# Split expert weights made during the attention tiles, and the down product in three split terms

**Profiler page.** The page is one execution under the profiler, slowest core; times in us unless marked ns, Lnnn a source line. Parts: engine busy times, 40 slices in busy tenths (PEclk is TensorE's granted clock), DMA queues, the critical chain, the costliest instruction groups (busy, mean ns, idle before and its releaser), DMA issues.

```text
span 1192.9 us, 26092 instructions
## 1 busy us (share of the span) xinstructions
PE 1129.3 (95%) x7573; PEld 1035.2 (87%) x7574; DVE 971.6 (81%) x2392; ACT 809.0 (68%) x1200; POOL 577.2 (48%) x537
## 2 busy tenths in 40 slices
PE   5989999999999999999999995299999999999997
PEld 3788999999999999999999994188888888888885
DVE  6767888889888889888888875488888888888884
ACT  4888777777777777777777741266666666666663
POOL 3514354545454554545454311446565545566553
PEclk8889999999999999999999998599999999999999
DMA  8645565555656464646555414133534555525430
GB/s 258 63 47 62 69 71 76 66 74 69 75 67 81 63 81 67 77 71 71 73 70 74 58 23 124 54 76 52 151 49 101 148 141 133 132 47 153 98 50 4
DMA packets 64005, 99.00 MB, mean 83 GB/s; under 512 B 11703, under 2 KB 38328, under 8 KB 63906
## 3 DMA queue, kind: packets, MB, share of 16 engines
q0 software_dynamic: 35824, 52.58, 35.5%
q1 hardware_dynamic: 28082, 45.19, 13.1%
HBM read 216.36 MB, written 19.10 MB: 197 GB/s over the span
## 4 chain that ended last, share of the span: by engine, by line
PE 89%; DVE 3%; DMA 3%; issue 2%; POOL 2%; ACT 2%; POOLq 0%; DVEq 0%; ACTq 0%
PE bank L1501 18%; PE bank L1236 16%; PE bank L1515 11%; PE bank L1348 10%; PE bank L1347 10%; PE bank L1349 10%; PE bank L1373 8%; PE bank L1378 4%; PE bank L1399 1%; DMA out<-ysc,cidx 1%; POOL rstd L444 1%; PE bank L1273 1%; DVE bst L837 1%; PE bank L1261 1%; DMA lists<-expert_lists,list_row 1%
## 5 line engine op out<-in xcount | busy, mean ns | idle before, releaser
L1347 PE MATMUL bank<-V,pc 128*128 128x258 f32 x1024 | 310.5, 303 | 0.0
L1348 PE MATMUL bank<-V,pc 128*128 128x258 f32 x1024 | 291.3, 284 | 0.0
L1349 PE MATMUL bank<-V,pc 128*128 128x258 f32 x1024 | 288.8, 282 | 0.0
L539 ACT ACTIVATE pc<-bank 128x512 fp32r<-128x512 f32 x256 | 153.2, 598 | 137.3 <-PE bank L1236 132.3
L1501 PE MATMUL bank<-wup,xT 128*128 128x512 f32 x948 | 241.2, 403 | 0.9 <-DVE xT L1144 0.9
L900 DVE TENSOR_TENSOR pc<-bank,pc 128x512 fp32r<-128x512 f32 x256 | 176.3, 689 | 61.7 <-ACT pc L539 57.9
L513 POOL DMA_INDIRECT out<-ysc,cidx x79 | 136.2, 1724 | 163.0 <-DMA out<-ysc,cidx 73.9
L1501 PEld LDWEIGHTS bank<-wup,xT 128*128 128x128 f32 x948 | 174.7, 191 | 36.3 <-DVE xT L1144 1.3
L429 POOL MEMSET adjb<- 128x1024 bf16 x128 | 152.0, 1188 | 104.3 <-DVE dmx L884 104.2
L1349 PEld LDWEIGHTS bank<-V,pc 128*128 128x128 f32 x1024 | 195.6, 191 | 0.0
L1348 PEld LDWEIGHTS bank<-V,pc 128*128 128x128 f32 x1024 | 195.4, 191 | 0.0
(11 more groups left out here) (163 smaller groups left out, 1701.7 us busy)
## 6 DMA issues: line engine op xcount, KB each, us to landing
wexp<-in_L_ffn_w SPq DMA_DIRECT2D x243, 512.0 KB, 8.4
adjb<-in_adj POOLq DMA_DIRECT2D x128, 256.0 KB, 6.1
token_rows<-xrow SPq DMA_DIRECT2D x32, 130.0 KB, 5.3
E<-in_x SPq DMA_DIRECT2D x8, 512.0 KB, 9.0
xin<-in_x SPq DMA_DIRECT2D x32, 128.0 KB, 5.1
out<-xin SPq DMA_DIRECT2D x32, 128.0 KB, 4.3
xg<-token_rows,gidx POOLq DMA_INDIRECT x79, 3.6
out<-ysc,cidx POOLq DMA_INDIRECT x79, 3.8
```

The costliest lines, as they stand in the source:

```text
L539: act_copy = lambda o, i: nc.scalar.activation(o, i, ACT.Copy)
L1347: mm(acc[:, 0:VW], hi, V[:, j, 0, :], start=j == 0, stop=False)
L1348: mm(acc[:, 0:VW], hi, V[:, j, 1, :], start=False, stop=False)
L1349: ins = mm(acc[:, 0:VW], lo, V[:, j, 0, :], start=False, stop=j == T - 1)
```

**Timings so far.**

| what | value |
|---|---|
| median of three runs | 1202.86 us |
| the profiled execution, its span | 1194.68 us, 1192.9 us |
| TensorE (PE) busy | 1129.3 us, 95% |
| VectorE (DVE) busy | 971.6 us, 81% |
| ScalarE (ACT) busy | 809.0 us, 68% |
| GpSimd (POOL) busy | 577.2 us, 48% |
| share of PE in the chain that ended last | 89% |
| mean granted clock of TensorE | 0.974 |

**Computes.**

```python
x = x + gnn(layernorm(x), adj, W, a, w_ih, w_hh, b_ih, b_hh)   # x 4096x256, adj 4096x4096
x = x + ffn(layernorm(x), gate_w, gate_b, w1, w2, w3)

def gnn(h, adj, ...):                 # graph attention, then a GRU cell
    Wh = h @ W
    att = softmax(where(adj > 0, leaky_relu(Wh @ a[:F] + (Wh @ a[F:]).T, 0.2), -9e15), axis=1)
    h_prime = att @ Wh
    gi, gh = h_prime @ w_ih.T + b_ih, h @ w_hh.T + b_hh
    ...                               # r, z, n; (1 - z) * n + z * h

def ffn(x, gate_w, gate_b, w1, w2, w3):   # 16 experts, top 2 of them for each token
    probs = softmax(x @ gate_w + gate_b)
    top_probs, top_idx = top_k(probs, 2)  # normalised to a sum of 1
    hidden = silu(x @ w1[e]) * (x @ w2[e])        # w1, w2: 256x512 for each expert
    return sum over the chosen e of top_prob * (hidden @ w3[e])   # w3: 512x256
```

**Modification.** Two of the three matrices of every expert (w1 and w3) are split once, in 32 jobs spread over the attention tiles: a load of 512 KB, a copy by ScalarE (hi), a subtraction by VectorE (lo), and a store of hi and lo to a scratch tensor in HBM. In the slots these two arrive already split, at 1 MB each; only w2 is still split in every slot. The product with w3 takes three fp32r terms in place of one float32 product, and VectorE makes the remainder of the hidden values for it. There are 4 weight buffers and not 8; a load waits for the number of finished slots that a fourth row of the table names. TensorE reads the number of the buffer of this slot as well as of the one before.

```diff
-    WB = 8
+    WB = 4
+    MH = KB * HID
+    JOBS = 2 * NE
...
+        stg = sb("stg", [P, 2, 2, MH], F32R, early)
...
+        wup = sb("wup", [P, 2, 2, MH], F32R, fs)
+        wexp = sb("wexp", [P, WB, 4, MH], F32R, fs)
+        wraw = sb("wraw", [P, WB, MH], F32, fs)
...
+        hidT = sb("hidT", [P, 2, HB * P], F32R, fs)
...
+        split_d = nc.dram_tensor("split_weights", (NE, 2, P, 2 * MH), F32, kind="Internal").ap()
...
+        def matrix(b, n, lo=0, hi=MH):
+            return wexp[:, b, n, lo:hi] if isinstance(b, int) else wexp[:, one(b), n, lo:hi].rearrange("p o f -> p (o f)")
...
+        def jobs(i):
+
+            at_tile = lambda k: max(k - 2, 0) * JOBS // (T - 3)
+            return range(at_tile(i), at_tile(i + 1)) if i < T - 1 else range(0)
...
+            def stage(j):
+                u = j % 2
+                if j < 2:
+                    sp.wait_ge(s_wtr, 13)
+                else:
+                    sp.wait_ge(s_jst[u], (j // 2) * 16)
+                sp.dma_start(stg[:, u, 1, :].bitcast(F32), (w1v, w3v)[j % 2][j // 2]).then_inc(s_win[u], 16)
+
+            def keep(j):
+                sp.wait_ge(s_jlo, j + 1)
+                sp.dma_start(split_d[j // 2, j % 2], stg[:, j % 2, :, :].rearrange("p k f -> p (k f)").bitcast(F32)).then_inc(
+                    s_jst[j % 2], 16)
...
+                for j in jobs(i - 1):
+                    keep(j)
+                for j in jobs(i):
+                    stage(j)
...
+                e, new, b, free = (table(sp, k, s) for k in (EXPERT, NEW, BUF, FREE))
                 if st is None or st >= WB:
-                    waits.append((s_fy, s - (WB - 1)))
...
+                    wait_apart(sp, (s_fy, free))
...
+                act_copy(stg[:, u, 0, :], stg[:, u, 1, :].bitcast(F32)).then_inc(s_jhi, 1)
...
+                    if c >= 6:
+                        for j in jobs(i):
+                            if c == 6 + j - jobs(i)[0]:
+                                staged_hi(j)
...
                 if st is None or st >= 2:
-                    waits.append((s_fh, s * 2 + (n - 3)))
...
+                    waits.append((s_fh, s * 2 - 2))
+                wait_apart(act, *waits)
+                act_copy(wup[:, r % 2, 0, :], raw(b)).then_inc(s_whi, 1)
...
+            def staged_lo(j):
+                u = j % 2
+                dve.wait_ge(s_jhi, j + 1)
+                V_.tensor_tensor(stg[:, u, 1, :], stg[:, u, 1, :].bitcast(F32), stg[:, u, 0, :].bitcast(F32),
+                                 ALU.subtract).then_inc(s_jlo, 1)
...
+                for j in jobs(i):
+                    staged_lo(j)
...
+            def hidden_lo(s):
+                dve.wait_ge(s_fte, s + 1)
+                V_.tensor_tensor(hidT[:, 1, :], tp2[:, :], hidT[:, 0, :].bitcast(F32), ALU.subtract).then_inc(s_ftl, 1)
...
                 if two_on:
-                    for n in range(2):
-                        split_lo(s + 2, (r + 2) % GR, b, n)
+                    split_lo(s + 2, (r + 2) % GR, b)
...
+                    hidden_lo(s)
...
             def slot(s, r, m, st):
                 here = st is None or st < SLOTS
                 if here:
+                    b0 = table(pe, BUF, s)
+                    waits = []
+                    if st is not None and st < KEPT:
+                        waits.append((s_w0[st], 48))
+                    if st != 0:
+                        waits.append((s_w[r], m * 48 + 48))
+                    wait_apart(pe, *waits)
                     pe.wait_ge(s_fxl, s + 1)
...
                         for k, a, b in terms:
-                            ins = mm(acc[:, 0:HID], xT[:, r % WR, a, k * P:(k + 1) * P],
-                                     wup[:, r % 2, n, b, k * HID:(k + 1) * HID], start=(k, a, b) == terms[0],
+                            lo, hi = k * HID, (k + 1) * HID
+                            w = wup[:, r % 2, b, lo:hi] if n == 1 else matrix(b0, W1 + b, lo, hi)
+                            ins = mm(acc[:, 0:HID], xT[:, r % WR, a, k * P:(k + 1) * P], w, start=(k, a, b) == terms[0],
                                      stop=(k, a, b) == terms[-1])
...
-                    pe.wait_ge(s_fte, s)
+                    pe.wait_ge(s_ftl, s)
...
-                    for k in range(HB):
-                        ins = mm(accp[:, 0:F], hidT[:, k, :],
-                                 wexp[:, one(b1), 2, k * F:(k + 1) * F].rearrange("p o f -> p (o f)"), start=k == 0,
-                                 stop=k == HB - 1)
+                    terms = [(k, a, b) for k in range(HB) for a, b in ((0, 0), (0, 1), (1, 0))]
+                    for k, a, b in terms:
+                        ins = mm(accp[:, 0:F], hidT[:, a, k * P:(k + 1) * P], matrix(b1, W3 + b, k * F, (k + 1) * F),
+                                 start=(k, a, b) == terms[0], stop=(k, a, b) == terms[-1])
```

More of the change, by code:

```diff
@@ L116, in gnn_moe @@
         wT = sb("wT", [P, 2, 2, KB, G3], F32R, gs)
+        early = ExitStack()
+        stg = sb("stg", [P, 2, 2, MH], F32R, early)
+        early.close()
         wnat = sb("wnat", [P, 2, 6, F], F32, gs)
@@ L166, in gnn_moe @@
         fs = ExitStack()
-        wup = sb("wup", [P, 2, 2, 2, KB * HID], F32R, fs)
-        wexp = sb("wexp", [P, WB, 3, KB * HID], F32, fs)
+        wup = sb("wup", [P, 2, 2, MH], F32R, fs)
+        wexp = sb("wexp", [P, WB, 4, MH], F32R, fs)
+        wraw = sb("wraw", [P, WB, MH], F32, fs)
         xg = sb("xg", [P, GR, RW], F32, fs)
@@ L172, in gnn_moe @@
         hid = sb("hid", [P, HID], F32, fs)
-        hidT = sb("hidT", [P, HB, P], F32, fs)
+        hidT = sb("hidT", [P, 2, HB * P], F32R, fs)
         ysc = sb("ysc", [P, WR, F], F32, fs)
@@ L180, in gnn_moe @@
         sci = sb("sci", [P, 2], I32, fs)
-        slot_val = sb("slot_val", [P, 3], F32, fs)
-        spread = sb("spread", [P, 3, SLOTS], F32, fs)
+        slot_val = sb("slot_val", [P, 4], F32, fs)
+        spread = sb("spread", [P, 4, SLOTS], F32, fs)
         esl = sb("esl", [P, SLOTS], F32, fs)
-        slot_tab = sb("slot_tab", [P, 3, SLOTS], I32, fs)
+        slot_tab = sb("slot_tab", [P, 4, SLOTS], I32, fs)
         list_row = sb("list_row", [P, 1], U32, fs)
@@ L280, in gnn_moe @@
         s_fm = sem("hidden_done")
+        s_win = [sem(f"weights_staged{u}") for u in range(2)]
+        s_jhi = sem("staged_hi_done")
+        s_jlo = sem("staged_lo_done")
+        s_jst = [sem(f"split_weights_stored{u}") for u in range(2)]
+        s_ftl = sem("hiddenT_lo_done")
         s_fth = sem("hidden_transposed")
@@ L312, in at, with raw @@
             return slice(t, t + size) if isinstance(t, int) else bass.ds(t, size)
-        EXPERT, NEW, BUF = range(3)
+        EXPERT, NEW, BUF, FREE = range(4)
         def table(eng, k, s):
-            return eng.value_load(slot_tab[0:1, k, at(s)], min_val=0, max_val=(NE - 1, 1, WB - 1)[k])
+            return eng.value_load(slot_tab[0:1, k, at(s)], min_val=0, max_val=(NE - 1, 1, WB - 1, SLOTS)[k])
         def one(b):
             return bass.ds(b, 1)
-        def matrix(b, n):
-            return wexp[:, b, n, :] if isinstance(b, int) else wexp[:, one(b), n, :].rearrange("p o f -> p (o f)")
+        def matrix(b, n, lo=0, hi=MH):
+            return wexp[:, b, n, lo:hi] if isinstance(b, int) else wexp[:, one(b), n, lo:hi].rearrange("p o f -> p (o f)")
+        def raw(b):
+            return wraw[:, b, :] if isinstance(b, int) else wraw[:, one(b), :].rearrange("p o f -> p (o f)")
+        W1, W3 = 0, 2
+        def jobs(i):
+            at_tile = lambda k: max(k - 2, 0) * JOBS // (T - 3)
+            return range(at_tile(i), at_tile(i + 1)) if i < T - 1 else range(0)
         def wait_apart(eng, *waits):
@@ L373, in _ @@
             sp.dma_start(lists_d[LISTS:LISTS + 1, :], nobody[0:1, 0:P]).then_inc(s_z, 16)
+            w1v, w2v = (w.rearrange("e (p k) h -> e p (k h)", k=KB) for w in (w1, w2))
+            w3v = w3.rearrange("e (p k) o -> e p (k o)", k=HB)
+            def stage(j):
[9 more added lines that the diff above has]
+                    s_jst[j % 2], 16)
             def body(i):
@@ L387, in body @@
                     sp.dma_start(rows[(i - 3) * P:(i - 2) * P, :], xrow[:, (i - 3) % 2, :]).then_inc(s_rows[(i - 3) % 2], 16)
-            w1v, w2v = (w.rearrange("e (p k) h -> e p (k h)", k=KB) for w in (w1, w2))
-            w3v = w3.rearrange("e (p k) o -> e p (k o)", k=HB)
             def first_weights():
                 sp.wait_ge(s_mm, T * CPT)
+                for u in range(2):
+                    sp.wait_ge(s_jst[u], (JOBS // 2) * 16)
                 for k in range(KEPT):
-                    for n, wv in enumerate((w1v, w2v, w3v)):
-                        sp.dma_start(wexp[:, k, n, :], wv[k]).then_inc(s_w0[k], 16)
+                    sp.dma_start(wexp[:, k, W1:W1 + 2, :].rearrange("p k f -> p (k f)").bitcast(F32), split_d[k, 0]).then_inc(s_w0[k], 16)
+                    sp.dma_start(wraw[:, k, :], w2v[k]).then_inc(s_w0[k], 16)
```

(78 more changed lines are left out.)

**Effect.** The edit cost 2.6% of the run time.

The changed kernel takes 1232.41 us in the median (1222.91 to 1236.22), the kernel before 1203.05 us in the same runs: 1.0256 times as long, with a 95% interval of 1.0219 to 1.0293. That is 29.4 us slower. The profiled execution of after has a span of 1231.4 us against 1192.9 us. This pair is 38.5 us apart, because the profiled execution before lay about 8 us under its median; where sums are taken from the two traces, they make up these 38.5 us.

A forecast was written before the change was run, and what follows sets the result against it. The prediction took TensorE to bound the slots: 24.5 us from the shorter down product, less 1 for attention tiles and added transfers, less 4 for the buffer number read, about 20 us faster, 1183 us, range 1174 to 1202.

The forecast's parts named there:

- The down product in three fp32r terms: In each slot: twelve fp32r products of 256 columns take 1.42 us, not 1.73, which removes 0.31 us a slot.
- TensorE bounds the slots: In the slots: TensorE's chain of waits runs without a gap, 5.22 us a slot; ScalarE's and VectorE's splits are off it.
- 1 us in all for added transfers and for the tiles with two jobs: Attention tiles: most of VectorE's 39 us of added work sinks into its idle time; 1 us allowed, added transfers included.
- The read of the buffer number at the start of a slot: New on TensorE's path in each slot, with the wait for weights: allowed 0.05 us a slot, 4 us.
- The rival named in the prediction: In each slot the read leaves TensorE unfed 0.4 us, costing 32 us, ending near 1210 us; slower by over 0.2%: 0.14.
- VectorE has room for the hidden remainder: In each slot VectorE drops a 1.22 us pass and gains one of about 0.69 us, ready before the up products end.
- the 24.5 us forecast for the shorter down product: Over 79 slots: the 0.31 us a slot taken off the down product was to win 24.5 us.

**Why the prediction was wrong.**

The change made the kernel 29.4 us slower, 1232.41 us against 1203.05, where 20 us faster was forecast. The main cause is the traffic of the weights: two of the three matrices now arrive as two halves, an expert brings 2.5 MB where it brought 1.5, and each load holds up the chain of indirect adds to the result. With the loads cut back to 1.5 MB alone, and everything else as in the change, the kernel took 1204.74 us. With the loads left large and only the adds made light, 16 rows of 128, it took 1208.56 us. Both edits, each at one end of the same mechanism, take back most of the loss; they overlap and are not to be added.

Point by point:

- The down product in three fp32r terms would take 1.42 us and not 1.73. Right: 1.43 us.
- TensorE bounds the slots, since the chain of waits runs through it without a gap, and so what it saves comes off the time. **This is the first step that failed.** It was true of the old kernel's TensorE, but not with room for a gain. The adds of the kernel before were almost full: over the slots the add fell behind the output that it adds, from 0.8 to 12.9 us, and a chain that names only the last to finish did not show it. (That they came every 5.18 us in the mean, beside a slot of 5.22 us, does not show it either, as an add cannot come before its slot's output; with light adds it was 5.17 us.) Taking half of the down product away in the kernel before, 68 us of TensorE's work, won only 11 us: VectorE then held the slots at 5.06 us, and in the profiled executions the last output came 11.2 us earlier, but the last add only 2.6 us earlier.
- The prediction gave 1 us in all for added transfers and for the tiles with two jobs, counted only in the attention tiles, and nothing for the larger loads in the slots. **This is the second step that failed, and the one that made the kernel slower.** In the slots, where the loads grew by 1 MB per expert and met a chain of small DMAs that wait for each other, they cost 27.7 us by the run with loads of the old size. The step behind a weight load went from 7.29 to 9.52 us at one and the same load, the mean step from 5.18 to 5.63 us, and 78 such steps make 35 us between the two profiled executions. In the attention tiles the term was nearly right: the same transposes of the last tiles started at 709.17 us and not 708.03, 1.1 us later, though the DMA share there rose from 0.55 to 0.77. Another 2.8 us came before the first slot, where the store of the expert lists took 7.96 us to land and not 5.13.
- The read of the buffer number at the start of a slot was allowed 0.05 us. It cost about 0.25 us: from the start of the hidden transposes to the first up product it took 0.65 to 0.68 us in two slots in a row, and 0.41 us with the read moved ahead. That is nearly all of the 0.31 us which the down product gave. It is not the main cause of the slower time, though: with the read moved alone the time fell by 3.8 us only. It is the next cost behind the adds: once they were light, moving it brought 20 us. The rival named in the prediction, such a gap of 0.4 us and 1210 us, had the right place and a size too large, and the slower outcome came mainly by another way. The Trainium skill, "DMA: Bandwidth & Descriptors", section "Latency and other measured facts", gives a `tensor_load` a floor of about 600 ns. The trace differs: the 158 loads of this kind by TensorE, which put a number of the table into a register, took 0.30 us in the median and 0.58 us at most.
- VectorE has room for the hidden remainder. Right for its work, but its order mattered: the remainder stands behind the scaled output, which waits for the adds (19.0 us in 9 waits, none before), and so the wait was passed on to the down product (15.6 us in 8 waits, of which 3.9 us belong to a late weight load).

How four buffers and the new release rule fare was not run by itself. In the trace of after, the load of the third expert went out at 792.15 us, after a wait of 10.4 us for the first slot's product that the old rule did not have. TensorE waited 3.91 us for it, and the slots around stretched from 4.9 to 10.0 and 5.6 us: some 6 us, argued from the trace alone. It is also part of why the change with the read moved and light adds won 4.4 us and not the 24.5 us forecast for the shorter down product: there the slot at the third expert still took 9.6 us. Another part is seen in that run's trace, and was not tested by itself: the read was moved in 7 of 8 slots, and in the eighth the up product began 1.0 to 1.5 us after the start of the hidden transposes and not 0.41, some 9 us in all.

**What to carry to other kernels.**

Before shortening the engine that the chain names, look for the queue that is almost as full: a chain of DMAs that wait for one another (here its lag behind the slots grew from 0.8 to 12.9 us) caps the gain and is the first to suffer from added traffic. Work that is saved by storing a larger form of the weights is paid for in bytes at the moment when they are loaded again, and here the price fell on the small transfers in flight beside them. A register that an engine must read before it can issue is better read while the engine still has work queued, not behind the last wait of the slot (here 0.41 us and not 0.65 from the transposes to the next product).

**What the runs showed of the hardware that was not expected.**

An indirect add of 128 rows of 1 KB that went out with 2.5 MB of loads in flight took 9.37 us to land, about 2.4 times the 3.74 to 3.96 us of its neighbours. It did not share the engines from the start: the first packet of GpSimd's queue moved 5.1 us after the start of this add, and 2.4 us after the start of the one before it (993.01 and 988.18 us). Only then did loads and adds move side by side, 80 packets of each in 2 us. In the kernel before, with 1.5 MB of loads, six adds that met a load also waited 4.5 to 5.4 us for the first packet, so the larger loads did not lengthen this wait. What grew is the rest of the step, from the first packet to the next add: 3.0 us in the median of those six, 4.8 us in the median of eleven such adds of the changed kernel, and 3.0 us again in seven of the changed kernel with its loads cut back to 1.5 MB. With no load about it is 2.5 us of a step of 4.64.

After TensorE had stood still for 3.91 us at the third expert's load, its next down product took 2.85 us, where the same timeline has 1.68 us for the one after it. The timeline of TensorE, and the busy times by stretch with the granted clock (third number from the end):

```profile
806.96 2.85 PE L1586 MATMUL bank<-wexp,hidT 128*128 x12 [3.91 <-DVE hidT L1201]
```

```profile
807.00:809.50 2.50, 2.50 (x12) 2.47 (x13) 1.86 (x5) 0.00 (x0) 2.16 (x2) 0.56 0.18 14
811.00:815.00 4.00, 4.00 (x25) 3.52 (x25) 2.36 (x6) 2.10 (x4) 2.14 (x2) 1.00 0.15 15
```

The clock was 0.56 of full speed in the mean of that stretch, near the lower of its two levels, 1.2 of 2.4 GHz, and back at full speed from 811 us on: this stall of TensorE cost more than its own length.
